# Expert tiles handed out after the fifteenth batch, 46 tiles in place of 40

## What was changed

The number of tiles grows from 40 to 46. The plans hand out 9, 8, 20 and 9 tiles. The third plan, after the fifteenth batch (number 14), now hands out partly filled tiles too; after it each expert's next row is set 128 rows further, so that the last batch's rows begin behind the gap. The padding rows are written once, with that plan: 4 x 128 rows behind the end of each of the eight regions, by eight transfers from one queue, in place of 128 rows per region from three queues with the last plan. The first tile of the third plan and the scatter of the last batch wait for them. The last plan counts started tiles as before. Fourteen tiles' worth of rows are set aside early in place of eight. The up weights have eight buffers in place of four. For batches 0 and 1 the power of -0.5 of the RMS norm is no longer GpSimd's `pow`, but eleven operations of VectorE (`a_root`: an integer guess and three Newton steps). The table of ranks is another one for every step; a few of its rows are shown.

```diff
 HA = HQ + HK
 HT = NH + NKV
 TOK = B * S
-REGION = TOK + P
-SLOTS = -(-(TOK // P + E - 1) // 4) * 4
+REGION = TOK + 2 * P
+SLOTS = 46
 IDLE = SLOTS - TOK // P
 ROWS = E * REGION + IDLE * P
 ROW = 264
+PADS = 4
 NCONST = dict(revexp=2 * E, base=E, ids=4, part=1, steps=E * (TOK // P), ends=E * (TOK // P), upto=E * E, slot=SLOTS * E,
               slotrow=SLOTS, half=HA)
 
@@ -88,7 +89,8 @@
 
@@ -88,7 +89,8 @@
 
     def __init__(self, sem, names, after, before):
         self.sem = sem
-        self.names = [names.split() + after.split() for _ in PLANS[:-1]] + [before.split() + names.split()]
+        self.names = [names.split() + after.split() for _ in PLANS[:-2]]
+        self.names += [before.split() + names.split() + ["skip", "fr"], names.split()]
 
     def upto(self, k, name):
-PLANS = [(7, 0, 9), (11, 9, 17), (14, 17, 23), (15, 23, SLOTS)]
+PLANS = [(7, 0, 9), (11, 9, 17), (14, 17, 37), (15, 37, SLOTS)]
-ONLY = dict(p_bT=(0,), p_bTc=(0,), p_plan=tuple(last for last, *_ in PLANS), q_sp=(B - 1,), q_act=(B - 1,), q_pool=(B - 1,))
+ROOTS = 2
+ONLY = dict(a_root=tuple(range(ROOTS)), a_pow=tuple(range(ROOTS, B)), p_bT=(0,), p_bTc=(0,), p_plan=tuple(last for last, *_ in PLANS), q_sp=(PLANS[-2][0],))
...
+    "a_root": (12, 41),
...
+    "f_oT": (289, 401, 543, 642, 784, 900, 1015, 1131, 1287, 1444, 1600, 1739, 1854, 1974, 2067, 2154),
...
+    "f_y": (311, 405, 555, 665, 795, 907, 1025, 1151, 1315, 1451, 1611, 1745, 1873, 1981, 2070, 2160),
...
+    "f_rank": (354, 484, 600, 721, 818, 955, 1075, 1216, 1360, 1542, 1682, 1790, 1921, 2012, 2098, 2204),
...
+    "f_scatter": (378, 620, 673, 734, 874, 1106, 1191, 1203, 1476, 1602, 1764, 1799, 1950, 2008, 2100, 2210),
...
+    "q_sp": (2093,),
+    "g_hT": (1266, 1276, 1377, 1388, 1407, 1533, 1624, 1646, 1786, 1844, 1889, 1977, 1982, 2026, 2048, 2051, 2071,
+        2156, 2158, 2170, 2186, 2203, 2206, 2228, 2234, 2253, 2254, 2266, 2284, 2292, 2308, 2317, 2319, 2333, 2359,
+        2362, 2371, 2384, 2394, 2397, 2407, 2414, 2427, 2438, 2443, 2457),
+    "g_up": (1269, 1294, 1408, 1532, 1596, 1620, 1653, 1753, 1788, 1905, 1958, 1987, 2006, 2060, 2074, 2097, 2113,
+        2163, 2165, 2173, 2197, 2208, 2225, 2232, 2235, 2256, 2262, 2280, 2286, 2293, 2315, 2320, 2340, 2344, 2360,
+        2365, 2375, 2400, 2404, 2408, 2416, 2428, 2440, 2449, 2459, 2471),
...
-        w_up = sb("w_up", [P, 4, FF])
+        w_up = sb("w_up", [P, 8, FF])
...
-                    if last == B - 1:
-                        sp.wait_ge(pads_out[0], 16 * 3)
-                        sp.wait_ge(pads_out[1], 16 * 3)
-                        sp.wait_ge(pads_out[2], 16 * 2)
+                    if k >= LAST - 1:
+                        sp.wait_ge(pads_out, 16 * E)
                         sp.wait_ge(idle_rows, 16 * IDLE)
                 wait(sp, z_v, s - 8, "idx")
                 at = sp.value_load(slots[0:1, 1, s:s + 1], min_val=0, max_val=ROWS - P)
@@ -615,24 +618,25 @@
 
             def g_w(s):
                 sp.wait_ge(r_v.sem, r_v.upto(plan_of(s), "row"))
-                wait(sp, up_t, s - 4, "x")
+                wait(sp, up_t, s - 8, "x")
                 e = sp.value_load(slots[0:1, 0, s:s + 1], min_val=0, max_val=E - 1)
-                sp.dma_start(w_up[:, s % 4, :], w1_d[bass.ds(e * P, P), :]).then_inc(w_in[s % 4], 16)
+                sp.dma_start(w_up[:, s % 8, :], w1_d[bass.ds(e * P, P), :]).then_inc(w_in[s % 8], 16)
 
             def q_sp(n):
-                sp.wait_ge(r_v.sem, r_v.upto(LAST, "pad"))
-                for e in range(3):
-                    at = sp.value_load(padpos[0:1, e:e + 1], min_val=0, max_val=E * REGION - P)
-                    sp.dma_start(routed[bass.ds(at, P), :], padrow[:, :]).then_inc(pads_out[0], 16)
+                sp.wait_ge(r_v.sem, r_v.upto(LAST - 1, "pad"))
+                for e in range(E):
+                    at = sp.value_load(padpos[0:1, e:e + 1], min_val=0, max_val=E * REGION - PADS * P)
+                    sp.dma_start(routed[bass.ds(at, PADS * P), :].rearrange("(a p) d -> p a d", p=P),
+                                 padrow[:].rearrange("p (a d) -> p a d", a=1).broadcast_to([P, PADS, ROW])
+                                 ).then_inc(pads_out, 16)
...
             def g_up(s):
                 pe.wait_ge(hT_s.sem, hT_s.upto(s, "x"))
-                wait_turn(pe, w_in[s % 4], s, 4, 16)
+                wait_turn(pe, w_in[s % 8], s, 8, 16)
                 claim("g_up", s)
...
-            def q_act(n):
-                act.wait_ge(r_v.sem, r_v.upto(LAST, "pad"))
-                for e in range(3, 6):
-                    at = act.value_load(padpos[0:1, e:e + 1], min_val=0, max_val=E * REGION - P)
-                    act.dma_start(routed[bass.ds(at, P), :], padrow[:, :]).then_inc(pads_out[1], 16)
-
...
+            def a_root(n):
+                dve.wait_ge(a_v.sem, a_v.upto(n, "ms"))
+                wait(dve, root_v, n - 1, "ym2")
+                nc.vector.tensor_scalar(guess1[:, 0], ms1[:].bitcast(I32), 1, None, ALU.logical_shift_right
+                                        ).then_inc(root_v.sem, 1)
+                dve.wait_ge(root_v.sem, root_v.upto(n, "shift"))
+                nc.vector.tensor_scalar(guess1[:, 1], guess1[:, 0], -1.0, float(0x5f3759df), ALU.mult, ALU.add
+                                        ).then_inc(root_v.sem, 1)
+                y, known = guess1[:, 1].bitcast(F32), "guess"
+                for k in range(3):
+                    dve.wait_ge(root_v.sem, root_v.upto(n, known))
+                    nc.vector.tensor_tensor(root1[:, 0], y, y, ALU.mult).then_inc(root_v.sem, 1)
+                    dve.wait_ge(root_v.sem, root_v.upto(n, f"yy{k}"))
+                    nc.vector.scalar_tensor_tensor(root1[:, 1], root1[:, 0], -0.5, ms1[:], ALU.mult, ALU.mult
+                                                   ).then_inc(root_v.sem, 1)
+                    dve.wait_ge(root_v.sem, root_v.upto(n, f"ym{k}"))
+                    if k < 2:
+                        nc.vector.scalar_tensor_tensor(turns1[:, k], root1[:, 1], 1.5, y, ALU.add, ALU.mult
+                                                       ).then_inc(root_v.sem, 1)
+                        y, known = turns1[:, k], f"y{k}"
+                    else:
+                        nc.vector.scalar_tensor_tensor(rs1[:], root1[:, 1], 1.5, y, ALU.add, ALU.mult
+                                                       ).then_inc(a_p.sem, 1)
+
...
             def f_place(n):
+                if n == PLANS[-2][0] + 1:
+                    dve.wait_ge(r_v.sem, r_v.upto(LAST - 1, "skip"))
                 dve.wait_ge(f_t.sem, f_t.upto(n, "rank"))
...
-                c, final = hi - lo, k == LAST
+                c, whole = hi - lo, k >= LAST - 1
...
-                if final:
-                    nc.vector.tensor_tensor(padf[:], rows, const["part"].broadcast_to([P, E]), ALU.add).then_inc(r_v.sem, 1)
-                    after("padf")
-                    nc.vector.tensor_copy(padpos[:], padf[:]).then_inc(r_v.sem, 1)
+                if k == LAST - 1:
+                    nc.vector.tensor_copy(padpos[:], rows).then_inc(r_v.sem, 1)
                 nc.vector.tensor_tensor(cnt[:], rows, fr[:, 0:E], ALU.subtract).then_inc(r_v.sem, 1)
                 nc.vector.tensor_tensor(fdiff[:], fr[:, 1:], fr[:, 0:E], ALU.subtract).then_inc(r_v.sem, 1)
                 after("dist")
                 nc.vector.tensor_tensor(full[:], over(cnt[:], TOK // P),
-                                        const["steps" if final else "ends"].rearrange("p (e k) -> p e k", e=E),
+                                        const["steps" if whole else "ends"].rearrange("p (e k) -> p e k", e=E),
                                         ALU.is_gt).then_inc(r_v.sem, 1)
                 after("full")
...
-                if not final:
+                if k == LAST - 1:
+                    after("row")
+                    nc.vector.tensor_scalar(rows, rows, float(P), None, ALU.add).then_inc(r_v.sem, 1)
+                    after("skip")
+                    nc.vector.tensor_copy(fr[:, 0:E], rows).then_inc(r_v.sem, 1)
+                elif not whole:
...
             def f_scatter(n):
+                if n == PLANS[-2][0] + 1:
+                    pool.wait_ge(pads_out, 16 * E)
...
-            def q_pool(n):
-                pool.wait_ge(r_v.sem, r_v.upto(LAST, "pad"))
-                for e in range(6, E):
-                    pool.indirect_dma_start(
-                        out=routed, out_offset=bass.IndirectOffsetOnAxis(ap=padpos[:, e:e + 1], axis=0),
-                        in_=padrow[:, :], in_offset=None).then_inc(pads_out[2], 16)
```

More of the change, by code:

```diff
@@ L117 @@
 ORDER = {
[L118 to L129, removed]
@@ L130 @@
-    "a_kTc": (23, 53, 115, 213, 271, 402, 527, 658, 792, 918, 1053, 1171, 1320, 1458, 1569, 1699),
[28 rows of a table removed]
[L159 to L167, removed]
@@ L177 @@
-    "d_lo": (116, 208, 300, 445, 579, 700, 814, 946, 1065, 1189, 1339, 1477, 1604, 1737, 1889, 2005),
```

(142 more changed lines are left out.)

68 lines of the change are left out of this document (2 added, 66 removed), and 132 rows, old and new, of the table ORDER.

## The computation

```python
x = layernorm(x + attn1(x))            # q, k: rms norm, rope; tanh cap; causal softmax
hn = layernorm(x) * g1 + b1; x = x + attn2(hn)
hn2 = layernorm(x) * g2 + b2
idx = argmax(hn2 @ gate_w + gate_b)    # 8 experts, top 1
mid = relu(einsum('th,ehf->etf', hn2, w1) + b1)      # h 128, f 512
y = einsum('etf,efh->eth', mid, w2) + b2
out = layernorm(x + x_res + y[idx, arange(T)])       # 4096 tokens
```

## Baseline

| | before |
|---|---|
| median of 3 runs | 718.81 us |
| profiled execution | 717.02 us, its span 715.3 us |
| TensorE matmul busy | 555.5 us (78%) |
| VectorE busy | 485.4 us (68%) |
| GpSimd busy | 432.6 us (60%) |
| ScalarE busy | 419.3 us (59%) |
| mean granted TensorE clock | 0.849 |
| chain that ended last, largest lines | DVE mx L1158 10%, POOL rs L1340 8%, PE out L823 6% |

### Its profile

The page is one execution under the profiler, slowest core; times in us unless marked ns, Lnnn a source line. Parts: engine busy times, 40 slices in busy tenths (PEclk is TensorE's granted clock), DMA queues, the critical chain, the costliest instruction groups (busy, mean ns, idle before and its releaser), DMA issues.

```text
span 715.3 us, 15082 instructions
## 1 busy us (share of the span) xinstructions
PE 555.5 (78%) x5145; PEld 332.8 (47%) x5145; DVE 485.4 (68%) x1335; ACT 419.3 (59%) x650; POOL 432.6 (60%) x446
## 2 busy tenths in 40 slices
...
GB/s 146 128 51 19 9 8 2 1 24 19 7 17 9 24 1 17 9 16 9 17 10 90 84 47 8 20 36 1 21 43 110 31 38 33 90 109 147 171 161 9
DMA packets 27898, 32.05 MB, mean 45 GB/s; under 512 B 6971, under 2 KB 19681, under 8 KB 27825
## 3 DMA queue, kind: packets, MB, share of 16 engines
...
q10 hardware_dynamic: 1584, 1.71, 0.8%
...
## 4 chain that ended last, share of the span: by engine, by line
PE 39%; DVE 23%; POOL 19%; issue 9%; ACT 5%; SPq 1%; DMA 1%; ACTq 1%; POOLq 0%; DVEq 0%
DVE mx L1158 10%; POOL rs L1340 8%; PE out L823 6%; PE ring_p L889 4%; PE out L708 4%; POOL stack L1343 4%; PE ring_s L809 3%; POOL p L1359 3%; PE ring_p L877 2%; PE ring_s L789 2%; PE ring_s L695 2%; PE ring_p L760 2%; PE ring_p L887 2%; PE out L732 2%; PE out L713 2%
## 5 line engine op out<-in xcount | busy, mean ns | idle before, releaser
L1158 DVE TENSOR_REDUCE mx<-ring_s 128x4 f32<-128x1024 f32 x128 | 149.9, 1216 | 21.4 <-PE ring_s L789 20.4
L950 ACT ACTIVATE p<-ring_s 128x1024 f32<-128x1024 f32 x128 | 125.7, 1030 | 20.8 <-PE ring_s L809 20.2
L919 ACT ACTIVATE p<-ring_s 128x1024 f32<-128x1024 f32 x96 | 95.4, 1025 | 68.1 <-PE ring_s L695 67.8
L1340 POOL TENSOR_TENSOR rs<-ms,small 128x40 f32<-128x40 f32 x16 | 108.5, 6779 | 37.3 <-DVE ms L1045 37.2
L1359 POOL TENSOR_SCALAR_AFFINE_SELECT p<-p 128x512 f32<-128x512 f32 (+1 forms) x96 | 76.6, 810 | 56.9 <-ACT p L923 56.5
L1343 POOL TENSOR_SCALAR stack<-stack 128x256 f16<-128x256 f16 (+1 forms) x96 | 64.7, 695 | 57.5 <-DVE stack L1150 42.0
L923 ACT ACTIVATE p<-p 128x1024 f32<-128x1024 f32 x96 | 98.1, 1064 | 0.5
L823 PE MATMUL out<-p,v 128*32 128x256 f32 x1024 | 73.9, 417 | 2.5 <-DVE rb L1216 1.6
L789 PE MATMUL ring_s<-kc,qs 32*128 32x256 f16 x512 | 52.5, 299 | 25.1 <-DVE mx L1158 19.9
L708 PE MATMUL out<-p,v 128*32 128x256 f32 x512 | 52.0, 485 | 7.8 <-POOL p L1359 5.4
L809 PE MATMUL ring_s<-qs,kc 32*128 32x256 f16 x512 | 50.4, 292 | 9.8 <-ACT p L950 3.5
(11 more groups left out here) (151 smaller groups left out, 1096.5 us busy)
## 6 DMA issues: line engine op xcount, KB each, us to landing
...
qs<-mT SPq DMA_DIRECT2D x64, 2.0 KB
out<-t_y,t_idx POOLq DMA_INDIRECT x40, 2.6
...
routed_rows<-row,pos POOLq DMA_INDIRECT x32, 2.6
```

What stands on the lines that cost most here:

```text
L919: nc.scalar.activation(p1[:, u], bank(f"b_sc{u}", n)[:], ACT.Tanh, scale=float(ISQ / CAP)).then_inc(b_s.sem, 1)
L950: nc.scalar.activation(p2[:, u], bank(f"e_sc{u}", n)[:], ACT.Exp, scale=float(ISQ)).then_inc(e_s.sem, 1)
L1158: nc.vector.tensor_reduce(mx2[:, t, 2 * pair:2 * pair + 2, 2 * k:2 * k + 2], bank(f"d_mx{j}", n)[:].rearrange("p (z g s) -> p z g s", z=2, ...
L1340: nc.gpsimd.tensor_tensor(rs1[:], ms1[:], half, ALU.pow).then_inc(a_p.sem, 1)
```

## Timing with the edit

The kernel now needs 4.9% more time.

The changed kernel takes 752.58 us (median of 10 runs, 749.0 to 755.42) against 718.74 us before (median of 10 runs, 710.87 to 724.59): 33.8 us more, ratio 1.0486 with a 95% interval of 1.0443 to 1.0529. The forecast was 718 us, 704 to 730. The profiled execution took 755.7 us with a span of 753.9 us. A kernel's runs also differ with the mean clock that TensorE was granted: the changed kernel took 749.0 us at 0.861 and 755.4 us at 0.843. Traces of two kernels can therefore lie a few microseconds apart for that alone.

A forecast was written before the change was run, and what follows sets the result against it. The prediction took TensorE to bound both ends of what is changed. Its terms, +15 +5 -12 -3 -6 = -1 on 718.8, gave 718 us, range 704 to 730.

The forecast's parts named there:

- Six more tiles: On TensorE's path: six tiles more at about 2.5 us each, forecast to add 15 us.
- The wait for the last plan: The 15 us from the last plan to its first tile would go, with twenty tiles at hand; worth about 12 us.
- The low clock: TensorE at half clock from 630 to 650 us: half of its cost on three or four tiles saved, 3 us.
- The padding's stall of 5 us: After the fifteenth batch's plan: 4.3 MB of padding ahead of its tiles takes about 25 us, TensorE stalls, about +5.
- The start: GpSimd's power, 6.8 us, twice in the first chain, replaced by VectorE operations: 9 us saved, 6 kept behind later slack.

## Afterwards

### Why the prediction was wrong

The kernel became 33.8 us slower (752.58 against 718.74 us) by three costs that add up, while the earlier hand-out of tiles brought nothing. By medians, one step after another: with the steps up to the third plan in the old order the changed kernel took 744.2 us (8 us less); with the up products of the third plan's tiles in the large PSUM banks as well, 734.3 us (10 us less); with 40 tiles in place of 46 as well, 720.3 us (14 us less), which is the time before. The largest is the six more tiles. The runs of one kernel spread by up to 10 us, so each share is good to a few microseconds.

The forecast had the first of these, the tiles, and missed the other two, the banks and the order, 18 us together. The rest of its miss lies in what it expected to gain, 16 us net from filling the wait for the last plan, the clock, the start and the padding, where the runs showed nothing.

- Six more tiles, forecast at 2.5 us each, +15: right. Taking them out of the kernel with the old order and the large banks gave 14.0 us, 2.3 us each. In its trace, and not in its total time alone, the part behind the end of batch 15 (the moment when `f_place` has written the positions of its rows) shrank from 77.5 to 61.7 us.
- The wait for the last plan, forecast as 15 us that go, worth 12: wrong, and at 12 us the largest term that failed. It was hardly a wait of TensorE. In the kernel before TensorE was busy 12.6 of the 15.9 us between the last plan and that plan's first tile, with tiles of the third plan at half clock for the first 6 us, so apart from the clock, filling the stretch could give back 3.3 us at the most. The forecast read the late first tile as an idle engine.
- The low clock, forecast to give back 3 us: it did, and the padding took them. Forty tiles with the old order and the large banks are the new scheme without the three costs, and that kernel took 720.3 us beside 719.8. In the 43.5 us behind the end of batch 14 its TensorE did the same work in 3.6 us less, at a granted clock of 0.84 in place of 0.73, but stood idle 3.7 us more, with 7.4 us of waiting for the rows that follow the padding. In the changed kernel itself the clock was at its lower level again, 0.50 from 634 to 645 us.
- A step put at nothing: the banks, a third of the loss. The forecast took 2.5 us a tile from the kernel before, whose last 17 tiles kept their up products in the two large PSUM banks that attention no longer used. The rule counts from the first tile of the last plan, and the change moved that from tile 23 to tile 37. The tiles between went back to the small banks, where a tile's transpose waited for ScalarE to empty an up product: 3.2 us a tile, TensorE busy 78% at full clock. Changing that one comparison gave 11.3 us in the changed kernel (741.3 us); these tiles then took 2.7 us each, with TensorE busy 86%, and the last nine 2.2 us with either rule. The Trainium skill, "Perfetto Trace Analysis", section "Optimization Strategy", says that the same gap repeated on the engine that should be saturated can mean too few buffers in SBUF or PSUM for the next tile; by that rule the trace agrees, with 13 waits of the transpose for the relu, 5.2 us in sum, in that stretch.
- Another step put at nothing: the order. The forecast treated the new table of ranks as one that changes only the end. It orders every step of every batch, and batch 14 ended at 631.1 in place of 616.0 us. With the old order up to there it ended at 619.5 us, and the kernel took 8.4 us less. The delay grows most behind the first two plans: from batch 7's end to batch 8's it took 43.2 us with the new order (382.7 to 425.9) against 34.0 before and 35.2 with the old order put back, from batch 11's to batch 12's 43.7 against 33.6 and 33.5. Part of this is work of other batches moved ahead, as TensorE had 319 matmuls in the 43.2 us against 279 in the 34.0, and the batch that followed gave back 3.7 and 5.5 us. Which of the steps the order holds up was not tried.
- The padding's stall of 5 us: the mechanism was there. In the kernel with 46 tiles, old order and large banks TensorE waited 7.4 us for the first rows, 6.6 of them at once, and with half the padding 4.5, 3.8 of them at once. The rate was not the 165 to 178 GB/s assumed: 4.3 MB took 16.6 us from first issue to last landing, at 343 GB/s in the 11 us in which most of it moved. In the changed kernel itself TensorE had batch 15's attention to do at that time and hardly waited for rows, so the padding was hidden behind the order's delay, and the two cannot simply be added. The Trainium skill, "Perfetto Trace Analysis", section "Engine Utilization", gives 358 GB/s as a core's share of memory bandwidth on trn2, where both cores of a pair use the memory, and says that a core alone can go above it, to about 435 GB/s. This kernel runs on one core, and the trace shows 343 GB/s, under both.
- The start, forecast to save 9 us and keep 6: wrong. Two powers of 6.8 us each did give way to eleven VectorE operations of 2.5 us in sum, but batch 0 ended at 139.2 us as before, and the new square root alone, in the kernel before, took 720.8 us beside 721.0. There batch 0 ended 2.9 us earlier, so most of the 9 us was lost within the first batch already. What took it there is not shown.

Three things stay open: why the new order is slower where it is, why the last nine tiles take 2.2 us and those of the third plan 2.7 in the same banks, and the parts that no run changed alone, which are the eight up buffers and the order of the steps behind the third plan.

The gap between the ends of batches 14 and 15 is 36.9 us in the changed kernel, 36.4 with old order and large banks, 32.2 with half the padding as well, and was 24.3 before. In the second of these the traces account for the 12 us by 7.4 us of waiting for rows and two more tiles done within the gap, about 5 us. The tiles are no loss, since they are then not left for the end.
